# Softmax sums: two padded transpositions and two VectorE shuffles in place of a GpSimd spread and four transpositions, with steps reordered

**Trace summary.** How to read it: one execution, slowest core, us unless ns; L and a number is a source line. 1 busy time by engine, 2 the same in 40 slices (tenths; PEclk the granted TensorE clock), 3 DMA queues, 4 the chain that set the end, 5 groups by cost and what they waited for, 6 DMA issues and landing times.

```text
span 583.8 us, 17157 instructions
## 1 busy us (share of the span) xinstructions
PE 552.6 (95%) x5128; PEld 511.9 (88%) x5128; DVE 486.9 (83%) x1752; ACT 490.5 (84%) x1545; POOL 436.2 (75%) x544
## 2 busy tenths in 40 slices
PE   3689999999999999999999999999999999999974
PEld 2678899999999999999999999999999999998763
DVE  4788888988888898888888988888898888888783
ACT  4369988998888899988889898888899898888871
POOL 4865888878878888878888887888888888865311
PEclk9889999999999999999999999999999999999999
DMA  7057556566765656676665666766566676555650
GB/s 216 0 125 185 137 130 168 139 154 165 181 161 143 153 145 160 150 179 164 143 158 138 161 161 168 173 164 145 135 157 162 158 181 166 131 129 137 147 146 36
DMA packets 52971, 86.85 MB, mean 149 GB/s; under 512 B 10256, under 2 KB 11792, under 8 KB 52880
## 3 DMA queue, kind: packets, MB, share of 16 engines
q1 hardware_dynamic: 52736, 85.50, 59.7%
q10 hardware_dynamic: 144, 0.26, 0.1%
HBM read 10.23 MB, written 8.39 MB: 32 GB/s over the span
## 4 chain that ended last, share of the span: by engine, by line
PE 86%; DVE 6%; issue 4%; ACT 2%; POOL 1%; DMA 1%; POOLq 0%; DVEq 0%; ACTq 0%
PE d_ps L781 44%; PE pt_ps L847 18%; PE o_ps L871 10%; PE s_ps L835 9%; PE d_ps L856 2%; PE d_ps L807 2%; DVE s_ps L513 1%; DMA xt<-in_x_dram 1%; ACT probs L686 1%; DVE st L470 1%; DVE qk_s L464 1%; ACT h L643 0%; POOL rs L306 0%; DVE nmax L513 0%; ACT qk_f L673 0%
## 5 line engine op out<-in xcount | busy, mean ns | idle before, releaser
L686 ACT ACTIVATE probs<-s_ps,nmax 128x256 f32<-128x256 f32 x512 | 239.4, 479 | 47.0 <-DVE nmax L513 37.7
L513 DVE CUSTOM_DVE_ANT_0 s_ps<-s_ps,far 128x256 f32<-128x256 f32 x512 | 205.7, 447 | 43.5 <-PE s_ps L835 42.4
L847 PE MATMUL pt_ps<-ident,probs 128*128 128x128 f32 x1024 | 155.7, 274 | 5.4 <-ACT probs_t L696 2.5
L847 PEld LDWEIGHTS pt_ps<-ident,probs 128*128 128x128 f32 x1024 | 116.2, 140 | 20.3 <-issue 13.2
L835 PE MATMUL s_ps<-qk_st 128*128 128x256 f32 x512 | 112.0, 300 | 1.4 <-ACT probs L686 1.4
L686 ACT ACTIVATION_READ_ACCUMULATOR probs<-s_ps,nmax 128x1 f32 x512 | 107.4, 210 | 0.0
L522 DVE COPY probs_t<-pt_ps 128x512 f32<-128x512 f32 x128 | 87.9, 686 | 17.0 <-PE pt_ps L847 16.8
L296 POOL TENSOR_TENSOR qk_s<-qk_f,qk_s 128x512 fp32r<-128x512 f32 x60 | 77.2, 1287 | 15.8 <-DVE qk_s L458 15.8
L696 ACT ACTIVATE probs_t<-pt_ps 128x512 f32<-128x512 f32 x128 | 78.1, 610 | 11.1 <-PE pt_ps L847 11.0
L296 POOL TENSOR_TENSOR attn_s<-attn,attn_s 128x512 fp32r<-128x512 f32 x31 | 43.4, 1400 | 53.1 <-DVE attn_s L444 53.1
L835 PEld LDWEIGHTS s_ps<-qk_st 128*128 128x128 f32 x512 | 79.1, 192 | 1.8 <-issue 1.4
(11 more groups left out here) (76 smaller groups left out, 1028.9 us busy)
## 6 DMA issues: line engine op xcount, KB each, us to landing
qk_st<-qk_s SPq DMA_DIRECT2D x512, 128.0 KB, 2.4
xt<-in_x_dram SPq DMA_DIRECT2D x32, 256.0 KB, 3.3
out_dram<-x SPq DMA_DIRECT2D x32, 256.0 KB, 2.6
adj_nat<-in_adj_dram ACTq DMA_DIRECT2D x1, 256.0 KB, 4.1
w_in<-in_L_gnn_weight_dram SPq DMA_DIRECT2D x1, 256.0 KB, 4.2
w_in<-in_L_gnn_Wq_dram SPq DMA_DIRECT2D x1, 256.0 KB, 5.3
w_in<-in_L_gnn_Wk_dram SPq DMA_DIRECT2D x1, 256.0 KB, 6.3
w_in<-in_L_gnn_Wv_dram SPq DMA_DIRECT2D x1, 256.0 KB, 5.7
```

The source lines that it names most:

```text
L513: last = nc.vector.tensor_tensor_reduce(bank[:, c, :], bank[:, c, :], far[:, c, :], 1.0, BIG, ALU.add, ALU.min, nmax[:, b.slot(2), h, c:c ...
L686: last = nc.scalar.activation(probs[:, h % 4, c, :], s_ps[h % S_BANKS][:, c, :], ACT.Exp, bias=nmax[:, b.slot(2), h, c:c + 1], scale=-1.0, ...
L847: last = nc.tensor.transpose(pt_ps[h % 2][:, d, P * c:P * (c + 1)], probs[:, h % 4, c, P * d:P * (d + 1)], ident[:, :])
```

**Timings so far.**

| | before |
|---|---|
| median of 3 runs | 588.26 us |
| profiled execution: time / span | 585.63 us / 583.8 us |
| TensorE matmul busy | 552.6 us, 95% |
| VectorE busy | 486.9 us, 83% |
| ScalarE busy | 490.5 us, 84% |
| GpSimd busy | 436.2 us, 75% |
| TensorE on the chain that ended last | 86% |
| mean granted TensorE clock | 0.994 |

**Computes.**

```python
# x: (32, 256, 256) f32, adj: (256, 256) f32, 8 heads of 32 columns
def _L0_gnn_ref(x, adj, weight, bias):
    y = jnp.einsum('nm,bmd->bnd', adj, x)
    return jnp.einsum('bnd,do->bno', y, weight) + bias

def _L1_gnn_ref(x, adj, Wq, bq, Wk, bk, Wv, bv, Wo, bo):
    q = (x @ Wq + bq).reshape(b, n, H, HD)
    k = (x @ Wk + bk).reshape(b, n, H, HD)
    v = (x @ Wv + bv).reshape(b, n, H, HD)
    scores = jnp.einsum('bqhd,bkhd->bhqk', q, k) / jnp.sqrt(jnp.float32(HD))
    scores = scores + (1.0 - adj)[None, None, :, :] * -1000000000.0
    attn = jax.nn.softmax(scores, axis=-1)
    out = jnp.einsum('bhqk,bkhd->bqhd', attn, v).reshape(b, n, d)
    return out @ Wo + bo

h = jnp.maximum(_layernorm(x, axis=-1), 0.0)
x = x + _L0_gnn_ref(h, adj, L0_gnn_weight, L0_gnn_bias)
h = jnp.maximum(_layernorm(x, axis=-1), 0.0)
x = x + _L1_gnn_ref(h, adj, L1_gnn_Wq, ..., L1_gnn_bo)
```

**Patch.**

`zinv` becomes a 128x128 tile for each half c of the rows, filled with ones at the start; VectorE's reciprocal writes 1/sum of head 4g+j to column 32j+g. TensorE transposes the two tiles into `d_ps[0][:, 0]`, so that partition 32j+g holds the values of that head. Two VectorE shuffles then spread partition g of each 32 over all 32, from PSUM to `zt[:, g]`. GpSimd's spread and ScalarE's copy to `zt` go. The transpositions and the weighted sum stand at h = 2 in place of 3 (outside the drain), with the scores of the heads around them in another order; the normalisation stands at h = 5 behind the minimum of head 7 in place of h = 4; ScalarE copies the probabilities of head 1 in place of VectorE, and does its copies of `yt`, `h1t` and of these before the exponentials of head 2 in place of after them.

```diff
-        zinv = sb("zinv", [P, C, H])
-        zrep = sb("zrep", [P, C, H, HD])
+        zinv = sb("zinv", [P, C, P])
...
-            nc.gpsimd.memset(ones[:, :], 1.0).then_inc(ident_ready, 1)
+            nc.gpsimd.memset(zinv[:, :, :], 1.0).then_inc(ident_ready, 1)
...
-            def replicate_sums(b):
-
-                wait(pool, zinv_ready, b.count(1, 1))
-                wait(pool, zt_mm, b.count(1, 0))
-                nc.gpsimd.tensor_tensor(
-                    zrep[:, :, :, :].rearrange("p c h d -> p (c h) d"),
-                    zinv[:, :, :].rearrange("p c h -> p (c h)").unsqueeze(2).broadcast_to([P, C * H, HD]),
-                    ones[:, :].unsqueeze(1).broadcast_to([P, C * H, HD]), ALU.mult).then_inc(zrep_ready, 1)
...
             def invert_sums(b):
                 wait(dve, exp_ready, b.count(H, H))
-                wait(dve, zrep_ready, b.count(1, 0))
-                nc.vector.reciprocal(zinv[:, :, :],
-                                     zsum[:, b.slot(2), :, :].rearrange("p h c -> p c h")).then_inc(zinv_ready, 1)
+                wait(dve, zt_mm, b.count(1, 0))
+                nc.vector.reciprocal(
+                    zinv[:, :, :].rearrange("p c (j e) -> p c j e", j=J)[:, :, :, 0:G],
+                    zsum[:, b.slot(2), :, :].rearrange("p (g j) c -> p c j g", g=G)).then_inc(zinv_ready, 1)
+
+            def spread_sums(b):
+
+                wait(dve, zt_mm, b.count(1, 1))
+                wait(dve, attn_f, b.count(1, 0))
+                for g in range(G):
+                    last = nc.vector.stream_shuffle(zt[:, g, :], d_ps[0][:, 0, :], mask=[g] * HD)
+                last.then_inc(zt_ready, 1)
...
-                    if h in (2, 4) and has(n, 0):
+                    if (h == 4 or h == 2 and draining(n)) and has(n, 0):
                         move_probs(b, h - 1)
...
-                    if h == (5 if draining(n) else 4) and has(n, -1):
+                    if h == (3 if draining(n) else 2) and has(n, -1):
+                        spread_sums(b.plus(-1))
+                    if h == 5 and has(n, -1):
                         if not draining(n):
                             normalise(b.plus(-1))
...
-                    if h == 4 and has(n, 2):
+                    if h == 5 and has(n, 2):
                         qk_high_part(b.plus(2), 0)
...
+                    if h == 1 and has(n, 3):
+                        move_yt(b.plus(3))
+                    if h == 1 and has(n, 2):
+                        move_h1t(b.plus(2))
+                    if h == 1 and has(n, 0) and not draining(n):
+                        move_probs(b, 1)
                     exponentials(b, n, h + 1)
...
-                    if h == 1 and has(n, 3):
-                        move_yt(b.plus(3))
-                    if h == 1 and has(n, 2):
-                        move_h1t(b.plus(2))
...
-                    if h == 3 and has(n, -1):
-                        move(b.plus(-1), zt[:, :, :], d_ps[0], zt_mm, attn_f, zt_ready)
...
             def transpose_sums(b):
 
-                wait(pe, zrep_ready, b.count(1, 1))
-                for g in range(G):
-                    for c in range(C):
-                        last = nc.tensor.transpose(
-                            d_ps[0][:, g, P * c:P * (c + 1)],
-                            zrep[:, c, HG * g:HG * (g + 1), :].rearrange("p h d -> p (h d)"), ident[:, :])
+                wait(pe, zinv_ready, b.count(1, 1))
+                for c in range(C):
+                    last = nc.tensor.transpose(d_ps[0][:, 0, P * c:P * (c + 1)], zinv[:, c, :], ident[:, :])
                 last.then_inc(zt_mm, 1)
...
+            def weigh_last(b, n):
+                if has(n, -1):
+
+                    if has(n, 3):
+                        wait(pe, yt_f, b.count(1, 4))
+                    elif has(n, 1):
+                        wait(pe, v_ready, b.count(1, 2))
+                    else:
+                        wait(pe, zt_ready, b.count(1, -1))
+                    transpose_sums(b.plus(-1))
+                    weighted(b.plus(-1))
+
             def step(b, n):
                 for h in range(H):
 
-                    if not (draining(n) and h in (0, 3)):
-                        scores(b, n, h + 2)
-                    if has(n, 0) and h != 3:
-                        transpose_probs(b, h)
-                    if draining(n) and h == 2:
-                        scores(b, n, 5)
+                    if draining(n):
...
+                        if h == 3:
+                            weigh_last(b, n)
+                            if has(n, 0):
+                                transpose_probs(b, h)
+                    else:
+                        if h not in (3, 5):
+                            scores(b, n, h + 2)
+                        if h == 2:
+                            weigh_last(b, n)
+                            scores(b, n, 5)
+                        if has(n, 0):
+                            transpose_probs(b, h)
+                        if h == 4:
+                            scores(b, n, 7)
...
-                    if h == 3 and has(n, -1):
-
-                        if has(n, 3):
-                            wait(pe, yt_f, b.count(1, 4))
-                        elif has(n, 1):
-                            wait(pe, v_ready, b.count(1, 2))
-                        else:
-                            wait(pe, zt_ready, b.count(1, -1))
-                        transpose_sums(b.plus(-1))
-                        weighted(b.plus(-1))
-                    if has(n, 0) and h == 3:
-                        transpose_probs(b, h)
```

More of the change, by code:

```diff
@@ L90, in gnn_attention_kernel @@
         eps = sb("eps", [P, C])
-        ones = sb("ones", [P, 1])
         adj_nat = sb("adj_nat", [P, C, N])
@@ L180, in gnn_attention_kernel @@
         pt_out = [sem("pt_out0"), sem("pt_out1")]
-        pv_mm, zinv_ready, zrep_ready, zt_mm, zt_ready = map(
-            sem, ("pv_mm", "zinv_ready", "zrep_ready", "zt_mm", "zt_ready"))
+        pv_mm, zinv_ready, zt_mm, zt_ready = map(
+            sem, ("pv_mm", "zinv_ready", "zt_mm", "zt_ready"))
         attn_f, attn_hi, attn_lo = sem("attn_f"), sem("attn_hi"), sem("attn_lo")
@@ L378, in step @@
             def step(b, n):
-                if has(n, -1):
-                    replicate_sums(b.plus(-1))
                 if has(n, 2):
@@ L924, in fill @@
                 project_v(first[1], 0)
+            def weigh_last(b, n):
[8 more added lines that the diff above has]
+                    weighted(b.plus(-1))
             def step(b, n):
                 for h in range(H):
-                    if not (draining(n) and h in (0, 3)):
-                        scores(b, n, h + 2)
-                    if has(n, 0) and h != 3:
-                        transpose_probs(b, h)
-                    if draining(n) and h == 2:
-                        scores(b, n, 5)
+                    if draining(n):
+                        if h not in (0, 3):
+                            scores(b, n, h + 2)
+                        if has(n, 0) and h != 3:
+                            transpose_probs(b, h)
[7 more added lines that the diff above has]
+                        if h not in (3, 5):
+                            scores(b, n, h + 2)
+                        if h == 2:
+                            weigh_last(b, n)
+                            scores(b, n, 5)
+                        if has(n, 0):
+                            transpose_probs(b, h)
+                        if h == 4:
+                            scores(b, n, 7)
                     if n is not None and draining(n + 1) and h == 7:
```

**Predicted.** The prediction took TensorE to bound the steady part, busy all 34.0 us of each 34 us stretch. Savings of 5.6 us over 31 batches plus 1.4 at the end made 7.0, taking 588.3 to about 581.5 us, between 578 and 587.

**Effect.** Faster: a run takes 1.0% less time than it did.

| | before | after |
|---|---|---|
| median | 588.43 us (587.09 to 589.26, 4 runs) | 582.91 us (579.51 to 583.53, 4 runs) |
| ratio | | 0.9897, 95% interval 0.9853 to 0.994 |
| profiled execution: time / span | 585.63 / 583.8 us | 583.53 / 581.7 us |
| mean granted TensorE clock of it | 0.994 | 0.988 |

The kernel became 1.0% faster.

A forecast was written before the change was run, and what follows sets the result against it.

The forecast's parts named there:

- the relief of GpSimd: Off the path, each batch: GpSimd loses 1.04 us; ScalarE swaps its 0.60 us copy of the sums for one of about equal length.
- that term: TensorE ahead of the weighted sum: two transpositions fewer save 0.18 us a batch, 5.6 us over 31 batches.
- a fixed price of the switch: Ahead of the weighted sum: what the 0.54 us group pays for switching stays; only half of 0.36 us is saved.
- the limit: VectorE, each batch: gives away a 0.69 us copy, gets two shuffles of 0.35 to 0.45 us, stays near 14.7 of 16.7.
- The feared waits: TensorE, each batch: held up 0.4 us by head 2's exponentials or the subtraction, losing 12 us; chance of slower 0.12.
- The strongest way to the other side: Three ScalarE copies before head 2's exponentials, and later normalisation: 12 us lost against 7 won, 593 us; slower 0.12.
- The end of the kernel: After the last reciprocal: 573.12 to 574.31 us falls away and, with two transpositions fewer, about 1.4 us is gained once.
- The chain reciprocal, spread, transposition: At the kernel's end: reciprocal, GpSimd's spreading and transpositions lie open, so shortening them gains about 1.4 us once.

**Why the prediction was right.**

**The main cause is TensorE's time for two transpositions.** In the steady part TensorE is busy for 34.00 of 34 us before and after, so only its own work sets the time. The group of transpositions ahead of the weighted sum went from 0.53 to 0.31 us, and a batch from 16.894 to 16.720 us. Putting two transpositions that nobody reads back into the changed kernel raised the batch from 16.721 to 16.933 us and the kernel from 580.0 to 586.2 us, 0.9986 (0.9962 to 1.001) of the kernel before. Nothing else in that kernel was undone, so the relief of GpSimd (1.04 us a batch) and of ScalarE, and the new order, gain nothing by themselves.

**The size of that term: 0.18 us a batch forecast, 0.174 measured, and the closeness is luck.** Two errors of the forecast cancel. It took half of 0.36 us, the time of four transpositions ahead of a product, and supposed that the rest of the 0.54 us ahead of the weighted sum was a fixed price of the switch. It is not fixed: from four to two the group fell by 0.21 to 0.22 us, about 0.11 a piece. Why one transposition less saves 0.11 us there, where four ahead of a product take 0.09 each, stays open. The Trainium skill, "TensorE: Matmul & The Clock Gate", section "Back-to-back issue gap", gives about 81 ns a matmul for a stream of loads and matmuls of 128 columns; by it two would save an estimated 0.16 us, and this trace shows more.

The other part was left out of the sum: the new order costs TensorE time. With the same new sums it made the batch 16.721 in place of 16.700 us, with the old sums 16.944 in place of 16.894. So 0.02 to 0.05 us a batch of the gain went back, without any wait, because the same work has other neighbours. From start to start, with the new sums, the three groups of scores that have new neighbours take 0.90 us in place of 0.82 and the transpositions of probabilities beside them 1.50 in place of 1.47, while the graph product takes 1.43 in place of 1.52. In the old order the new sums saved 0.194 us a batch, less than their group's 0.22: the products for q and of the output each took 0.01 us longer there than with the old sums, and why is not shown. The new sums in the old order took 580.55 us, no more than can be told from the changed kernel's 580.0; the order alone took 588.88 against 586.77 us, 1.0029 (1.0009 to 1.0049).

**VectorE did not become the limit.** The forecast was 14.7 of 16.7 us and shuffles of 0.35 to 0.45 us. (It read VectorE's work before as 29.4 of 34 us; the windows have 29.3 and 29.2, which changes nothing.) The shuffles took 0.46 us each, 0.39 from start to start, and VectorE works 30.3 of 34 us, 14.9 of a batch. Even with the old order and the copy of head 1's probabilities left to it, at 30.97 of 34, TensorE did not wait in the steady part. The Trainium skill, "VectorE: DVE Perf Modes", section "The perf-mode tier table", has the shuffle at its slowest rate for every type and place, about 2400 ns for 2048 columns; scaled to 256 that is an estimated 0.30 us without any fixed part. The trace has 0.46 for a whole shuffle and 0.39 from start to start, both above it.

**The feared waits stayed away in the steady part.** The strongest way to the other side was that exponentials behind three ScalarE copies, or a later normalisation, would hold up TensorE by 0.4 us a batch. The exponentials of head 2 did come 2.0 us later: they started 0.20 us before the transposition of `h1` in the old timeline (314.42 against 314.62) and 1.82 us behind it in the new one (315.71 against 313.89). TensorE had other work meanwhile, since the weighted sum of 1.86 us now stands between. The subtraction on GpSimd ended 2.2 us before its product. Only in the first step, which has no weighted sum, did TensorE gain waits for exponentials (1.63 and 0.57 us); those in the drain stood there before. Its waits of that kind in the changed kernel (total, times, longest, in us), where the kernel before has 1.4 us in 2 waits for the scores' bank and 1.6 in 3 for the transpositions':

```profile
PE s_ps L833 <- ACT probs L684: 3.0, 3, 1.6
...
PE pt_ps L845 <- ACT probs L684: 1.9, 3, 0.7
```

The 1.6 us is in that step. Before, a wait of 1.24 us for VectorE's copy stood there, so the net loss was small. How small is not shown: up to the first weighted sum the new order took 0.55 us more than the old with the new sums, and 0.61 us less with the old sums, with half-clock stretches at other places in each trace.

**The end of the kernel: 1.4 us forecast, 1.1 measured.** The forecast took off the whole 1.19 us from GpSimd's spread to the transpositions and 0.18 us for two of these. The chain reciprocal, spread, transposition was open, as said, but its shortening was over-sized: in TensorE's order of work the output product of the batch before stands ahead of the transpositions. The timeline of a second trace of the changed kernel, with the clock at its upper level:

```profile
566.64 1.68 PE L779 MATMUL d_ps<-wo_s,attn_s 128*128 128x256 f32 x12
...
567.53 0.24 DVE L514 RECIPROCAL zinv<-zsum 128x16 f32<-128x16 f32 x1
...
568.16 0.38 PE L853 MATMUL d_ps<-ident,zinv 128*128 128x128 f32 x2
568.47 1.93 PE L866 MATMUL o_ps<-probs_t,v_sb 128*32 128x256 f32 x32
```

The reciprocal is ready at 567.77, but the transpositions start at 568.16, right behind the product. From the product's start to the weighted sum it takes 1.83 us. Before, from this timeline, it took 574.87 - 571.91 = 2.96 us:

```profile
571.91 1.62 PE L781 MATMUL d_ps<-wo_s,attn_s 128*128 128x256 f32 x12
...
574.31 0.63 PE L856 MATMUL d_ps<-ident,zrep 128*128 128x128 f32 x4 [0.77 <-POOL zrep L332]
574.87 1.93 PE L871 MATMUL o_ps<-probs_t,v_sb 128*32 128x256 f32 x32
```

That is 1.13 us saved.

**The sum.** At the same mean clock (0.994) the changed kernel's span is 577.5 us, in its second trace, and that of the kernel before 583.8. The 27 steady batches, from the first weighted sum to the 28th, gave 27 x 0.173 = 4.7 us. The four batches of the drain gave 2.2 us, of which the end has 1.1, two transpositions fewer in each of the other three some 0.6, and a wait for exponentials that fell away 0.26. The start-up took 0.4 us more, and the part behind the last weighted sum 0.1 us more. (The new order puts 0.68 us of work from ahead of the weighted sum behind it, in the start-up and the steady part; that is allowed for.) In all 6.3 us, where the forecast was 7.0, and the medians of the two sets of runs show 5.5 and 6.8. The forecast's own sum is 588.3 - 7.0 = 581.3, which it rounded to 581.5. In the first trace of the changed kernel half-clock stretches over two output products and in the start-up account for most of the 4.2 us by which it is longer than the second. Executions of one kernel spread so much (577.69 to 581.18 us, 579.51 to 583.53 us), the longer ones as a rule at the lower mean clock. So the forecast of 581.5 us for a median of 582.91 is as near as this spread allows, and that both medians lie within 1.5 us of it says nothing of the single terms.

**What to carry to other kernels.**

Where one engine is busy throughout, count its work: here what was taken off it came back nearly in full, and relieving the others, which never made it wait, gained nothing. Price such work by the distance from start to start ahead of the same neighbour, since four transpositions took 0.36 us ahead of one product and 0.53 ahead of another. A number that has only to be repeated along partitions need not be repeated before a transposition: transpose one padded tile and spread it with VectorE behind it. Try such a change first without reordering the rest; here the old order had room for it, and the new order gave back a little in every batch. And price an open chain at the end against what stands ahead of it in the engine's own queue.

**What the runs showed of the hardware.**

- A shuffle of 256 f32 columns from PSUM took 0.46 us on VectorE (0.44 to 0.50 over 64 of them), 0.39 from start to start, and its mask load 0.01 us.
- Four transpositions of 128x128 f32 held TensorE for 0.36 us ahead of a 128-wide product, 0.09 each, and for 0.52 to 0.54 us ahead of the weighted sum's 32-wide matmuls, where two took 0.31: 0.11 for each one more. This was not expected and is not explained.
- The same two score matmuls held TensorE for 0.24 us between a product and transpositions, for 0.32 us behind transpositions and for 0.34 us behind the weighted sum.
- In all six traces the half-clock stretches lie only in the start-up and the drain, where TensorE waits, and not at the same places from execution to execution: a product of 12 matmuls then took 2.88 in place of 1.68 us. The Trainium skill, "TensorE: Matmul & The Clock Gate", section "What's actually happening", says of the start of a kernel that the number of its matmuls at the lower level varies from run to run. The start-ups of the changed kernel's two traces agree: the same product took 2.90 us in one and 1.66 in the other. For the drain the traces alone show it.
